# Maxima of the attention scores taken bank by bank, two steps earlier, with their rows transposed six steps ahead

### Which function is being tuned?

```python
q = _ln(q, g_q); k = _ln(k, g_k)          # layer 0 alone
attn = jax.nn.softmax(jnp.einsum('bhqd,bhkd->bhqk', q, k) * HD ** (-0.5), axis=-1)
o = jnp.einsum('bhqk,bhkd->bhqd', attn, v)
o = o.transpose(0, 2, 1, 3).reshape(B, N, H) @ w_proj + b_proj
x = x + g_msa[:, None, :] * o
```

### What was edited?

Three things are changed. The maxima of one step are taken with two reductions of 128 x 512, one for each bank, and the next matmul into a bank waits only for that bank's own reduction. The maxima run 14 steps ahead, and their rows are transposed 6 steps ahead; the ScalarE copy and the DMA of the rows follow at the same distance behind the transposes as before. One of three transposes of the next batch's `xn` moves by a step. As the bank plan is built from the step numbers, the order in which the uses take turns in `ps_x` changes too.

```diff
-MAX_LEAD = 12
+MAX_LEAD = 14
 NORM_AT = -75
-XT_AT = [-70, -70, -67]
+XT_AT = [-70, -69, -67]
...
-ROWS_AT = [8 * g - 4 for g in range(NG)]
+ROWS_AT = [8 * g - 6 for g in range(NG)]
...
             def max_scores(n, b, g, u):
...
-                if n >= 1:
-                    pe.wait_ge(max_done, n)
                 for jl in range(2):
+                    m = 2 * n + jl
+                    if m >= 2:
+                        pe.wait_ge(max_done, m - 1)
...
             def max_rows(b, g):
                 group = b * NG + g
-                pe.wait_ge(max_done, STEPS * group + STEPS)
+                pe.wait_ge(max_done, 2 * (STEPS * group + STEPS))
...
             def maxima(n, b, g, u):
...
-                dve.wait_ge(max_full, 2 * n + 2)
-                dve.reduce_max(neg_max[:, group % 2, :, pr, i:i + 1], ps_m[:, :, :], AX, negate=True
-                               ).then_inc(max_done, 1)
+                for jl in range(2):
+                    dve.wait_ge(max_full, 2 * n + jl + 1)
+                    dve.reduce_max(neg_max[:, group % 2, jl, pr, i:i + 1], ps_m[:, jl, :], AX, negate=True
+                                   ).then_inc(max_done, 1)
```

### Where does the old version spend its time?

The page is one execution under the profiler, slowest core; times in us unless marked ns, Lnnn a source line. Parts: engine busy times, 40 slices in busy tenths (PEclk is TensorE's granted clock), DMA queues, the critical chain, the costliest instruction groups (busy, mean ns, idle before and its releaser), DMA issues. The chain is left out here.

```text
span 1569.9 us, 19484 instructions
## 1 busy us (share of the span) xinstructions
PE 1294.1 (82%) x7033; PEld 896.7 (57%) x7033; DVE 835.0 (53%) x1377; ACT 594.6 (38%) x1117; POOL 404.9 (26%) x385
## 2 busy tenths in 40 slices
PE   6458889898938994668888998499895995999998
PEld 1434334433326994544444333388795985888997
DVE  2426465566438655045555665265757557445445
ACT  2223466556633321215555666343321221122221
POOL 1454244342136003223241431320425005000000
PEclk9666899989968997858999999789987998999999
DMA  6011101111022000011111110220012001000000
GB/s 206 16 38 53 46 29 53 43 51 57 1 73 63 1 1 16 10 59 47 46 46 46 48 61 9 72 65 1 28 49 76 0 0 46 1 0 0 15 15 30
DMA packets 36556, 59.47 MB, mean 38 GB/s; under 512 B 5791, under 2 KB 19604, under 8 KB 36482
## 3 DMA queue, kind: packets, MB, share of 16 engines
q1 hardware_dynamic: 36482, 58.50, 11.3%
HBM read 27.49 MB, written 2.41 MB: 19 GB/s over the span
## 5 line engine op out<-in xcount | busy, mean ns | idle before, releaser
L870 DVE TENSOR_REDUCE neg_max_a<-ps_m 128x2 f32<-128x1024 f32 x256 | 313.8, 1226 | 277.4 <-PE ps_m L551 277.2
L1614 PE MATMUL ps_y<-W_m,HHI_m 128*128 128x288 f32 x1440 | 299.3, 301 | 40.0 <-DVE HLO_m L1504 39.7
L1598 PE MATMUL ps_h<-XS_m,W_m 128*128 (+3 forms) x1260 | 321.3, 400 | 4.9 <-DVE W_m L1432 4.9
L693 ACT ACTIVATE probs_a<-ps_e 128x512 f32<-128x512 f32 x512 | 272.4, 596 | 124.0 <-PE ps_e L540 123.2
L1364 ACT ACTIVATE G_m<-ps_h,b1T 128x512 f32<-128x512 f32 x180 | 123.4, 689 | 463.4 <-PE ps_h L1598 461.5
L1614 PEld LDWEIGHTS ps_y<-W_m,HHI_m 128*128 128x128 f32 x1440 | 242.0, 193 | 59.3 <-DVE HLO_m L1504 47.3
L1598 PEld LDWEIGHTS ps_h<-XS_m,W_m 128*128 128x128 f32 (+1 forms) x1260 | 233.8, 192 | 48.4 <-issue 5.3
L1614 PE MATMUL ps_y<-W_m,HLO_m 128*128 128x288 f32 x720 | 215.1, 299 | 0.0
L1502 DVE CAST HHI_m<-G_m 128x512 fp32r<-128x512 f32 x180 | 87.1, 484 | 227.9 <-ACT G_m L1364 227.7
L619 PE MATMUL ps_x<-Wqkv,XS_a 128*128 128x432 f32 (+1 forms) x448 | 132.4, 454 | 51.2 <-DVE ON_a L906 26.7
L551 PE MATMUL ps_m<-STK 54*128 54x512 f32 x512 | 126.8, 492 | 54.5 <-DVE neg_max_a L870 35.2
(11 more groups left out here) (173 smaller groups left out, 1151.1 us busy)
## 6 DMA issues: line engine op xcount, KB each, us to landing
STK<-src_a SPq DMA_DIRECT2D x384, 72.0 KB
raw_m<-in_L_cond_w SPq DMA_DIRECT2D x18, 576.0 KB, 4.0
X<-in_x SPq DMA_DIRECT2D x1, 2304.0 KB, 14.4
gates<-mod_rows SPq DMA_DIRECT2D x4, 576.0 KB, 4.0
out<-X SPq DMA_DIRECT2D x4, 576.0 KB, 3.0
raw_m<-in_L_cond_w SPq DMA_DIRECT2D x14, 144.0 KB, 2.6
wm_s<-in_L_cond_w_mod SPq DMA_DIRECT2D x1, 1728.0 KB
wm_s<-in_L_cond_w_adaln SPq DMA_DIRECT2D x1, 1728.0 KB
```

The costliest lines, as they stand in the source:

```text
L693: act.activation(probs[:, tile % 3, pr, jl, :], ps_e[:, e % E_RING, :], ACT.Exp, scale=SCALE).then_inc(exp_done, 1)
L870: dve.reduce_max(neg_max[:, group % 2, :, pr, i:i + 1], ps_m[:, :, :], AX, negate=True).then_inc(max_done, 1)
L1598: mm = pe.matmul(ps_h[:, c % 3, :], W1[e % n_slots][0:r, w, P * c:P * c + P], XS[0:r, x, bass.ds(b * NB, NB)], start=(m == 0), stop=(m == ...
L1614: mm = pe.matmul(ps_y[:, k, 0:C], h[:, c % 3, cols], w2[:, w, c, :], start=(c == 0 and m == 0), stop=(c == NHC - 1 and m == 2))
```

### What were the times without the change?

| what | value |
| --- | --- |
| time, median of 3 | 1577.99 us (1575.3 to 1578.88) |
| profiled execution, own time | 1571.89 us |
| profiled execution, span | 1569.9 us, mean granted clock 0.887 |
| TensorE busy | 1294.1 us (82%) |
| VectorE busy | 835.0 us (53%) |
| ScalarE busy | 594.6 us (38%) |
| reductions of the maxima | 256, 1226 ns each, 313.8 us |
| matmuls for the maxima | 512, 492 ns each, from 107.9 to 967.2 us |

### What was expected?

The prediction took TensorE to set the pace in the attention steps, losing time in waits. Gains of 21 + 15 us less 3 us of costs, about 33 us, gave 1545 us, range 1526 to 1564 us.

### Did it help?

The edit saved 3.3% of the run time.

The kernel after takes 1524.33 us (median of 4, 1522.75 to 1528.92) against 1576.64 us before, measured beside it: a ratio of 0.9672 (95% interval 0.9645 to 0.9698), 52 us less.

A forecast was written before the change was run, and what follows sets the result against it.

The forecast's parts named there:

- the sum of 33 us: Whole forecast gain in both layers' attention: 21 + 15 less 3, about 33 us.
- the price of the waits for ON: TensorE before QKV products, attention: product takes the other bank, no longer waits for ON; 9 us and 7 us off.
- The ring of two banks: Maxima in attention steps: 60% off TensorE's waits for the reduction, 10 us in layer 0 and 7 us in layer 1.
- the loop of matmul pair and reduction: Maxima in bare attention steps: closed loop of 1.85 us becomes some 1.45 us, bounded by VectorE alone, 0.4 us less.
- VectorE's part of the estimate: Maxima on VectorE: two reductions estimated at 0.7 us each, half of 1.23 plus a fixed part, some 1.45 us.
- The earlier DMA of the rows: Rows of maxima, attention: DMA issued two steps earlier, ahead of the stack loads' second half; 2 us and 1 us off.
- The costs: Attention: 0.15 us more VectorE work a step, idle there; about 1 us more exponent waits; a bank wait per batch; 3 us.
- the strongest way to a loss: Stack loads land after the maxima need them: 2 us for each of 30 groups, clock drops, 1590 us; slower: 0.03.

### Why was the prediction wrong?

The forecast was 1545 us, with a range down to 1526 us; the measured time is 1524.33 us. The direction was right and the time just below the range, but that nearness is partly luck: of the sum of 33 us, 17 us were for something that gives nothing, and what does give something was priced at less than half.

**The main cause.** Before, the first QKV product of a tile took the bank that the output transposes of the step before had filled, and TensorE stood 1.9 us until VectorE had finished its reduction and then written the normalised output ON. The transpose of the rows of maxima, which stood between the two uses, sent it there. With the rows transposed two steps earlier the product takes the other bank. Moving that transpose behind the product, in the kernel before and with nothing else, took 39 us off (1577.42 to 1538.48 us); putting the wait alone back into the kernel after cost 34 to 42 us (37 us by the medians, 1561.12 against 1524.33 us; 42 us by the ratios to before; 34 us against a kernel run beside it that has none of these waits and is as fast as after). Another 12 us came with the earlier transposes of the rows.

**The step that failed: the price of the waits for ON.** The prediction took 9 us for layer 0 and 7 us for layer 1 off waits of 13.5 and 9.4 us, that is, their listed length, less what the moved xn transpose keeps. That is 16 us where 34 to 42 us were measured. It went wrong in two ways. It forecast no effect on the clock for the gain, although it named one for the loss: with the waits put back TensorE was idle for 24.5 us more and spent 40.6 us more at half clock, and its busy time for the same matmuls rose by 15.1 us. Before, 13 of 32 QKV products in the steps with scores ran at least partly at half clock, 11 of them right behind such a wait; after it 3. And the rows for layer 1 were read from 760 us on, though that layer's attention begins at 673 us: the whole of it had 13.1 us of these waits, not 9.4.

**The ring of two banks was credited with 17 us and brings none.** The prediction took the loop of matmul pair and reduction to be 0.4 us shorter in each bare step, bounded by VectorE alone, and so took 60% off the waits for the reduction (for layer 1 it took 7 us off the 8.7 us of its rows, which is more than 60%). With the two reductions and the ring alone the kernel took 1575.49 us (ratio 0.9990, 0.9966 to 1.0015, which leaves it some 5 us at most), and the kernel after without them 1526.11 us against 1524.33 us. VectorE's part of the estimate was even too cautious: two reductions take 1.29 us in a row and not 1.45 us, against 1.23 us for one over both banks. What the step overlooked is that the two matmuls of a pair run side by side, on different rows of the array (within 10 ns of each other in all 256 pairs before), and that the products with V stand behind the pair in TensorE's order. The pair is through only when its second matmul is, and that waits for the second reduction, which ends no earlier than the single one did: from a pair to the products with V two steps on it was 2.18 us without the ring and 2.21 us with it. The listed waits fell from 35.2 to 8.1 us because they moved between the two matmuls of a pair, where the view counts them as busy; the starts of the second matmuls lie 45.5 us behind those of the first in sum, from 0.8 us before.

**The earlier DMA of the rows, 3 us,** was right in kind: waits of 3.4 us before, none after. It comes with a second part that the prediction did not have. From the kernel with the order changed alone (1538.48 us) to the kernel after without the ring (1526.11 us) there are 12 us more, and between their traces 8.6 us of waits of the rows' own transpose for ON and 4.9 us for the rows' DMA disappear, while 4 us of waits of the QKV products for ON remain. The listed waits for the reduction grew by 4.3 us between the two, so all of these come to some 5 us net, and the time at half clock is 10.5 us shorter. How the 12 us divide was not tried, and stays open.

**The costs, 3 us,** were about right: the exponents' listed waits grew by 2.2 us over both layers (11.9 to 14.1 us), and the moved xn transpose is worth nothing either way (1527.10 us with it put back). The late loads of the stacks, which the prediction named as the strongest way to a loss, did not come: no wait of the maxima for them is listed behind the first of each layer, 9.7 and 9.3 us after, 9.9 and 9.4 us before.

So two errors hid each other in part: 17 us for a mechanism that gives nothing, and 16 us for one that gives some 40. The runs' own sum is 39 us for the order and 12 us for the earlier rows, 51 of the 52 us measured.

### What carries over to other kernels?

Where uses take turns in a ring of banks, look at which use comes two places ahead of each one, and how long that one's reader takes: moving a 0.3 us transpose by one place in the order took 39 us off here. Price a wait on TensorE by what follows it too: here 25 us of waits of about 2 us each cost 34 to 42 us, as the work behind them ran partly at half clock. A finer hand-over between two engines gains only if something can start on the first half; before crediting it, look whether the two halves already run side by side, and compare the start of the next work and not the list of waits.

### What did the runs show of the hardware?

Two matmuls of 54 rows each, one on rows from 0 and one on rows from 64, began within 10 ns of each other in all 256 pairs of the kernel before. In the kernel after the program has a wait between them, and 148 of 256 pairs still do; in 66 the second begins over 0.45 us later. Such a wait inside a pair does not show as idle time: the group's busy time rose from 126.8 to 164.3 us.

A single stop of 1.9 to 2.4 us was often followed by half clock: in the kernel before, 11 of the 14 QKV products right behind such a stop ran slowly, at 2.0 to 2.9 us against 1.65 us at full clock, and 3 did not. Of all 32 QKV products in the steps with scores 13 ran slowly with these stops, and 3 in the kernel after. The Trainium skill, in TensorE: Matmul & The Clock Gate, section What's actually happening, says that the throttled state is the default and activity releases it; the traces agree in so far as the stretches with fewer stops have less of it, 154.0 us before and 96.4 us after.

A reduction of 128 x 512 is recorded with 686 ns, one of 128 x 1024 with 1226 ns, but two of the small ones back to back take 1.29 us, so that the second starts about 0.61 us after the first. The Trainium skill, in Vector Engine (DVE) Microarchitecture Reference, section Measured stream behaviour on trn2, gives 1.0417 ns per column and about 75 ns per instruction after queue overlap. For 512 columns that is an estimate of 608 ns: right for the distance of starts, low for the recorded duration of one.
